# Added products in TensorE's three waits of the tail, and a new order table for the eight steps of a Mamba and FP4 feed-forward layer

### What does this kernel compute?

```python
def layer(x):                       # x: (4, 1024, 128), float32
    x = layernorm(x + mamba(x))
    x = layernorm(x + ffn(x))
    return x

def mamba(x):                       # 256 inner channels, 16 states, 4 taps
    x_main, z = split(x @ in_proj_w.T + in_proj_b)
    xc = silu(causal_depthwise_conv(x_main, conv_w) + conv_b)
    B, C, dt = split(xc @ x_proj_w.T + x_proj_b)      # 16, 16, 1
    delta = softplus(dt)
    # for each token: h = exp(A * delta) * h + delta * B * xc
    #                 y = sum over states of h * C, + D * xc
    y = y * silu(z)
    r = y @ out_proj_w.T + out_proj_b + x
    return layernorm(r) * ln_gamma + ln_beta

def fp4_linear(x, w):               # blocks of 16 along k, scale = amax / 6
    return fp4(x) @ fp4(w).T        # grid 0, .5, 1, 1.5, 2, 3, 4, 6

def ffn(x):                         # 128 -> 352 -> 128
    h = silu(fp4_linear(x, w_gate)) * fp4_linear(x, w_up)
    return fp4_linear(h, w_down)
```

### What was edited?

In the tables many pieces move by one to three slots: ScalarE's by-token products (`by_token`), the first half's rounding (`round_h`), GpSimd's selections (`select`), TensorE's rows, convolution and transposes, and on ScalarE the normalisation that writes x1 (`x1`). No piece is added or left out. In the tail a helper `turn_over` issues 128x512 float32 products of the identity and the gated tokens into a PSUM bank that nobody reads at that time: 9 behind the output projection, 3 between the transposes of the first and the second pair of quantised columns, and 7 behind the last gate and up products.

```diff
--- before.py
+++ after.py
@@ -321,17 +321,17 @@
             return r_ps if c in (CH, CH + 1) else f_ps[:, :]
 
 
-        TE_AT = dict(x1qT=0, down=(0, 1, 1, 1), gate_up=(2, 3, 6, 8), bias=5, residual=9, turn=7, rows=(8, 10),
-                     ssm=12, out_proj=(9, 9), x_tok=(13, 16), xT=17, conv0=(18, 18, 20, 20), conv1=(22, 23, 23, 25),
-                     z=(27, 28), hqT=(29, 31), down_res=30, sums_from=11, sums_lag=5)
-        AC_AT = dict(x1qT=3, gate_up=(3, 6, 8, 9), y=(7, 7), out=8, rows=10, silu_z=13, silu_gate=9, ssm=13, ln=13,
-                     x_tok=(13, 14), xT=15, conv=22, step_h=22, x1=25, order_dt=25, silu_conv=27, z=(27, 28),
-                     step_x1=27, hqT=(29, 31), by_token=(0, 5, 9, 19, 20, 24), save=(11, 15, 30))
-        VE_AT = dict(stats_out=1, mom_out=1, skip=7, gate=7, stats_r=9, mom_r=13, amax_h=(11, 12), centre=13,
-                     sum_s=15, stats_s=17, inv_h=18, mom_s=20, scaled_h=(19, 19), add_h=(22, 22), round_h=(22, 25),
-                     amax_x1=23, scaled_x1=25, add_x1=28, round_x1=29)
-        GP_AT = dict(select=(1, 3, 4, 10, 11), out=1, xb=3, hidden=(4, 4), rstd_r=6, scale_h=8, softplus=9, rstd_s=10,
-                     scale_x1=12, back_h=(13, 14), back_x1=14)
+        TE_AT = dict(x1qT=0, down=(0, 1, 1, 1), gate_up=(2, 4, 6, 8), bias=4, residual=9, turn=7, rows=(9, 10),
+                     ssm=12, out_proj=(9, 9), x_tok=(13, 16), xT=18, conv0=(19, 19, 19, 19), conv1=(22, 23, 24, 24),
+                     z=(27, 29), hqT=(28, 30), down_res=30, sums_from=11, sums_lag=5)
+        AC_AT = dict(x1qT=2, gate_up=(3, 6, 8, 9), y=(7, 7), out=8, rows=10, silu_z=13, silu_gate=9, ssm=13, ln=13,
+                     x_tok=(13, 15), xT=17, conv=21, step_h=22, x1=22, order_dt=25, silu_conv=26, z=(27, 28),
+                     step_x1=27, hqT=(27, 31), by_token=(0, 4, 8, 18, 23, 24), save=(12, 15, 27))
+        VE_AT = dict(stats_out=2, mom_out=2, skip=7, gate=7, stats_r=9, mom_r=12, amax_h=(11, 13), centre=14,
+                     sum_s=16, stats_s=17, inv_h=18, mom_s=18, scaled_h=(18, 19), add_h=(21, 23), round_h=(23, 25),
+                     amax_x1=22, scaled_x1=27, add_x1=28, round_x1=29)
+        GP_AT = dict(select=(1, 4, 4, 10, 12), out=1, xb=4, hidden=(4, 4), rstd_r=5, scale_h=8, softplus=8, rstd_s=9,
+                     scale_x1=12, back_h=(12, 13), back_x1=14)
 
         def sum_slot(h):
 
@@ -1725,6 +1725,13 @@
                 if p > 0:
                     last.then_inc(down_filled, 1)
 
+            gated_tokens = gate_z[:, LAST % 3, 0, :]
+
+            def turn_over(bank, times):
+
+                for _ in range(times):
+                    T.matmul(bank, ident[:, :], gated_tokens, start=True, stop=True)
+
             assert sum_slot(2 * N - 6) < SLOTS
             late_sum(N - 3, 1)
             x1q_transposed(LAST - 1)
@@ -1745,14 +1752,19 @@
             t_gate_up(3)
             out_proj(LAST, 0)
             out_proj(LAST, 1)
-            for c in range(CH):
-                t_hq_transposed(c)
+            turn_over(y_ps[:, 0, :], 9)
+            t_hq_transposed(0)
+            t_hq_transposed(1)
+            turn_over(y_ps[:, 0, :], 3)
+            t_hq_transposed(2)
+            t_hq_transposed(3)
             down_residual(LAST - 1)
             t_down(0)
             t_down(1)
             x1q_transposed(LAST)
             for c in range(CH):
                 t_gate_up(CH + c)
+            turn_over(dbx_ps[:, 0, :], 7)
             t_hq_transposed(CH)
             t_hq_transposed(CH + 1)
             t_down(2)
```

### What does the profiler show before the change?

The page is one execution under the profiler, slowest core; times in us unless marked ns, Lnnn a source line. Parts: engine busy times, 40 slices in busy tenths (PEclk is TensorE's granted clock), DMA queues, the critical chain, the costliest instruction groups (busy, mean ns, idle before and its releaser), DMA issues.

```text
span 596.0 us, 10546 instructions
## 1 busy us (share of the span) xinstructions
PE 540.5 (91%) x3776; PEld 443.8 (74%) x3776; DVE 478.4 (80%) x724; ACT 467.8 (78%) x850; POOL 467.7 (78%) x365
## 2 busy tenths in 40 slices
PE   6898999999999999999999999999997998796355
PEld 3366878887888797978797797879796888684234
DVE  3378989878799978998798968997799889975642
ACT  2598878699889879999799979997999686714342
POOL 1057778887998888988898979899899989895343
PEclk9999999999999999999999999999999999999587
DMA  3412231232122312122224123131113212000000
GB/s 102 182 68 75 28 150 72 91 93 87 71 91 44 135 71 89 39 90 71 89 90 107 73 71 109 10 152 71 70 39 89 93 69 89 0 2 19 0 18 18
DMA packets 21999, 43.62 MB, mean 73 GB/s; under 512 B 3025, under 2 KB 16828, under 8 KB 17852
## 3 DMA queue, kind: packets, MB, share of 16 engines
q1 hardware_dynamic: 21948, 42.96, 21.9%
HBM read 40.58 MB, written 2.37 MB: 72 GB/s over the span
## 4 chain that ended last, share of the span: by engine, by line
PE 66%; DVE 17%; ACT 7%; issue 5%; POOL 3%; DMA 1%; SPq 0%; DVEq 0%; ACTq 0%; POOLq 0%
PE dbx_ps L1463 18%; PE y_ps L1482 12%; DVE hs L1079 10%; PE f_ps L1369 5%; PE dbx_ps L1455 5%; PE gr_ps L1533 4%; ACT dA L742 3%; PE f_ps L1562 3%; PE gr_ps L1514 2%; PE f_ps L1420 2%; PE f_ps L1407 2%; DVE ff_q L1192 1%; PE gr_ps L1546 1%; PE y_ps L1491 1%; PE f_ps L1556 1%
## 5 line engine op out<-in xcount | busy, mean ns | idle before, releaser
L524 POOL TENSOR_TENSOR hc<-hs,C_rep 128x1024 f32<-128x1024 f32 x128 | 302.7, 2371 | 54.8 <-DVE hs L1079 49.6
L1463 PEld LDWEIGHTS dbx_ps<-sel_B,x_tok 128*128 128x128 f32 x1280 | 159.1, 192 | 36.7 <-DVE hs L1079 17.2
L742 ACT ACTIVATE dA<-dt_rep,A_neg 128x512 f32<-128x512 f32 x254 | 177.6, 716 | 10.0 <-DVE hs L1079 9.5
L1463 PE MATMUL dbx_ps<-sel_B,x_tok 128*128 128x128 f32 x1280 | 174.6, 280 | 9.2 <-DVE hs L1079 7.5
L1079 DVE TENSOR_TENSOR_SCAN hs<-dA,dbx_ps 128x512 f32<-128x512 f32 x128 | 153.6, 1211 | 31.3 <-PE dbx_ps L1463 25.1
L1079 DVE TENSOR_TENSOR_SCAN hs<-dA,h_last,dbx_ps 128x512 f32<-128x512 f32 x128 | 159.4, 1268 | 22.7 <-PE dbx_ps L1463 17.1
L1482 PE MATMUL y_ps<-ident,hc 128*128 128x128 f32 x1024 | 145.7, 273 | 0.3 <-POOL hc L524 0.3
L1482 PEld LDWEIGHTS y_ps<-ident,hc 128*128 128x128 f32 x1024 | 118.5, 141 | 1.0 <-POOL hc L524 0.7
L754 ACT ACTIVATE dbx_tok<-x_tok,Bdt_tok 128x256 f32<-128x256 f32 x192 | 93.5, 500 | 1.6 <-PE dbx_ps L1455 1.5
L1455 PEld LDWEIGHTS dbx_ps<-ident,dbx_tok 128*128 128x128 f32 x384 | 44.6, 140 | 34.0 <-DVE hs L1079 17.2
L1455 PE MATMUL dbx_ps<-ident,dbx_tok 128*128 128x128 f32 x384 | 58.8, 276 | 8.7 <-DVE hs L1079 7.7
(11 more groups left out here) (249 smaller groups left out, 753.1 us busy)
## 6 DMA issues: line engine op xcount, KB each, us to landing
C_rep<-C_dram SPq DMA_DIRECT2D x32, 1024.0 KB, 4.7
x_front<-in_L_attn_x_dram SPq DMA_DIRECT2D x8, 256.0 KB, 2.8
x_epi<-in_L_attn_x_dram SPq DMA_DIRECT2D x8, 256.0 KB, 3.0
dt_raw<-dt_dram SPq DMA_DIRECT2D x7, 256.0 KB, 5.6
out_dram<-out_sb SPq DMA_DIRECT2D x7, 256.0 KB, 2.5
hs<-in_L_attn_in_proj_w_dram SPq DMA_DIRECT2D x1, 256.0 KB, 2.6
C_dram<-ssm_rows SPq DMA_DIRECT2D x8, 32.0 KB, 1.6
out_dram<-out_sb SPq DMA_DIRECT2D x2, 128.0 KB, 1.8
```

Of the source, the lines that this page charges most:

```text
L524: G.tensor_tensor(hc[:, j % HC_RING, :, :], hs[:, j % H_RING, :].rearrange("p (m t) -> p m t", m=BLKS), C_rep[:, at:at + 1, :].broadcast_t ...
L742: A.activation(dA[:, j % DA_RING, m, :], dt_rep[:, :] if j else y_ps[:, 1, :], ACT.Exp, scale=A_neg[:, m, n:n + 1]).then_inc(dA_ready, 1)
L1463: last = T.matmul(dbx_ps[:, m, c * P:(c + 1) * P], x_tok[:, g % 2, c, m * P:(m + 1) * P], sel_B[:, i % SEL_RING, at + c, :], start=True, s ...
```

### How long did it take before?

| what | value |
|---|---|
| time, median of 3 | 596.53 us |
| the profiled execution's own time | 599.32 us |
| its span | 596.0 us |
| TensorE busy | 540.5 us (91%) |
| VectorE, ScalarE, GpSimd busy | 478.4, 467.8, 467.7 us |
| share of the chain that ended last | TensorE 66%, VectorE 17%, ScalarE 7% |
| last product of the output projection ends | 547.4 us |
| granted TensorE clock, 550 to 565 us | 0.50 |
| granted clock, 565 to 570 and 570 to 575 us | 0.81, 1.00 |
| granted clock, 575 to 580, 580 to 585 and 585 to 590 us | 0.72, 0.50, 0.76 |

### Did it help?

The kernel now needs 0.79% less time.

The changed kernel takes 591.88 us (median of 8 runs, 591.1 to 593.84) against 596.57 us before (8 runs, 595.42 to 598.16). The ratio is 0.9921, with a 95% interval of 0.9907 to 0.9936: 4.7 us faster, 3.8 to 5.5 by the interval. Further runs of the same kernel gave 593.11 us against 596.10 (ratio 0.9934, 0.9912 to 0.9957). A ratio comes from all the runs and not from the two medians, so a gain "by the ratio" can differ from the difference of the medians: here it is 3.9 us, against 3.0.

What follows compares the result with a forecast made beforehand. The prediction took TensorE as full in the middle steps (127.49 of 128 us busy) and its clock as limiting the tail. From 596.5 us, 2.8 less for the tail and 0.5 for the steps gave 593.2, range 589.5 to 597.0.

Steps and rivals of the forecast that it cites:

- the tail: Behind the last scan: added products hold TensorE's clock, taken at 2.8 us less.
- the steps: Eight steps' order tables: moving TensorE's products removes no work, only waits at step ends change; 0.5 us less, within 2.5 either way.
- 3.8 us less at best: Behind the last scan, clock held: 2.6 us on chain work, 1.0 in the last wait, some 0.2 on products behind it.
- the first gap: Idleness of 3.0 us between nine added products ending near 555.1 and quantised products at 558.09; clock may fall.
- the three products behind: Added products after the first quantised transposes; at half speed they would hold back the second pair's transposes by about 2 us.
- the 2.6 us: TensorE's chain work from 561.89 us to near 567, at full clock: 0.77 + 0.85 + about 0.95 us less.
- the last gap: Idleness of about 1.5 us after the seven added products near 572.3 to 578.4; the clock should hold.

### Why was the prediction right or wrong?

The forecast was 593.2 us, faster by 3.4 us, and the kernel takes 591.9 us, faster by 4.7. The direction and the range (589.5 to 597.0) held. The division of the gain did not: by the traces the steps gave 2.2 us where 0.5 was forecast, and the tail 1.6 where 2.8 was. One term was 1.7 us too small and the other 1.2 too large, so that the sum came out near is in part luck.

**Main cause.** The kernel is faster for two reasons of about equal weight: the new order tables take short waits of TensorE out of the steps, and the added products hold its clock for most of the tail. With the new tables alone the kernel took 594.20 us against 597.79 (ratio 0.9944, 3.3 us), with the added products alone 594.22 us (ratio 0.9949, 3.1 us). The tables are what the forecast missed. The prediction argued that TensorE is busy 127.49 of 128 us in the middle, so that moving its products removes no work, and gave the steps 0.5 us. That is the step that failed. It took a busy share for a lack of waits. In each middle step TensorE stood twice in front of products placed for a scan, for 0.38 and 0.26 us in one step and 0.20 and 0.32 in the next: once behind a scan that three half-tile operations of 0.88 us on VectorE had held back, once behind a scan that had waited 0.87 us for ScalarE's decay. Part of this was not written as idle time, since pipelined matmuls overlap their modelled ends. Two middle steps shrank from 129.91 to 128.23 us, 1.0 us of it in late starts of over 0.12 us and 0.7 in smaller ones, and the stretch from the first gate product to the last output projection from 439.0 to 434.1 us.

What the forecast could have read was in the chain of waits over the same stretch: before, 5.4% of it ran through VectorE's scans and 2.8% through ScalarE's decays. A chain that leaves the "full" engine shows that the engine is not what limits.

**Parts of the tables alone.** With only the three entries of VectorE's half-tile operations moved, two middle steps took 129.61 us, and the share of ScalarE's decays in the chain over them rose from 2.8 to 8.3%. With these entries and ScalarE's new table the kernel took 618.66 us, with these entries and TensorE's new table 609.54 us, against 596.10 before (one run each). There TensorE waited for ScalarE to drain a bank, up to 1.5 us at a time. So none of the three parts tried gives what the four tables give together. Which entries are needed was not isolated, and no kernel took the new tables of TensorE and ScalarE together without GpSimd's.

**A loss that was not foreseen.** In the first step the new tables are 2.7 us slower in the trace: 61.99 against 59.31 us from the first row product to the first gate product, and 61.98 with the tables alone. The first scan of the second step starts at 95.87 us there, against 92.90 with the added products alone, after waits of VectorE for placed products of up to 1.89 us. This is why 4.9 us of gain in the later steps comes out as less. Which entries lose it, no run tells.

**The tail, mechanism right.** The prediction said that the work of TensorE on the chain is paid at half clock and would cost half with the clock held, 3.8 us less at best. With the added products alone, the clock stayed at 1.00 and the tail took 47.3 us instead of 50.7: 3.4 us, and 3.1 us in the times by the ratio. It also said that the first gap keeps 3.0 us of idleness (measured 3.01), that the clock may fall there, and that the three products behind would then hold back the next transposes. In the whole change that happened in both profiles. In the first the clock was at 0.50 from 554.7 until about 558 us, the three products took 4.44 us instead of 2.74, and the tail gained 1.6 us.

**The tail, sizes off.** The products were to hold back the next transposes by about 2 us and leave 0.5 of the 2.6 us that a held clock saves there. They held them back by 1.2 us (input ready at 557.64, transposes at 558.87). From the first transposes of the quantised columns to those of x1 it took 10.48 us before, 9.17 with the fall and 8.05 without, so 1.3 of 2.4 us were left. And the statement that the last gap, of 1.5 us, should hold the clock failed in both profiles: in the first it fell at about 578.6 us, behind a gap of 1.53 us and 1.7 us of work, and the last pair's transposes took 1.33 us instead of 0.87. Expected was 2.8 us for the tail as a mean of both cases; it was 1.6 us in the traces of the whole change.

**What a fall costs.** The fall of 554.7 to 558.1 us lasted 3.4 us, the one from 578.6 to 582.0 as long. The Trainium skill, TensorE: Matmul & The Clock Gate, "Terms", prices throttled time by its missing share of the clock; by that rule, an estimate, each costs 1.7 us. The traces give less: 1.1 us for the first (9.17 against 8.05 us), and 0.6 us for the second (13.3 against 12.7 us from the third pair's transposes to the end). Where the clock held, TensorE waited 0.35 and 0.79 us for GpSimd in front of the next transposes, and that part of the fall costs nothing.

**The sum.** In the traces the tables give 2.7 - 4.9 = -2.2 us and the tail -1.6 us, together 3.8 us. The times say 4.7 (3.8 to 5.5) and, in the second set of runs, 3.9 us. The parts alone add to 6.4 us in the times by the ratios, 1.7 more than the whole; the two falls of the clock cost 1.8 us in the trace (49.1 against 47.3 us), which is as much. The profiled spans differ by 5.8 us, but 1.95 of that lies in the setup, whose code is the same: in some executions, of one and the same kernel too, it takes longer, while the clock is at 0.50 near 29 us. This late setup also colours the medians. Of two profiles with it, the span is 591.8 us for the change and 590.0 with 11 and 8 instead of 9 and 7 added products in the first and the third wait, where the clock held through both waits. Where executions are put together by their mean clock, so that the late setup is on both sides or on neither, the spans give 3.2 to 3.4 us for the added products alone, 2.8 to 3.0 for the tables alone and 3.7 us for the whole change (591.8 against 595.5 us, both with it). For the first runs of the kernel before, against which 4.7 us was measured, the mean clocks are not on record.

### What carries over to other kernels?

An engine that shows 99.6% busy can still lose more than 1% in short waits, as TensorE did here: follow the chain through one period of the loop, and compare start-to-start times of equal products with their usual price. Slots of several engines that fill and drain the same buffers form one table, and a part of a good new one can be far worse than the old one. Products that only keep the clock up stand in the way of real ones should it fall all the same (1.2 us here; shorter ones were not tried), and the gaps that they leave have to be looked at in the kernel as it finally runs: the same products left the clock up with the old tables and not with the new. And where an execution can start in two ways, compare like with like before a median is believed: the traces say that it hid a gain of 1.8 us, and it lent one to the half-tile entries.

### What did the hardware show that was not expected?

Equal gaps did not have equal effects. Behind 3.0 us of idleness the clock fell in two profiles (at about 554.7 us in one, 0.8 us after work had begun again) and stayed at 1.00 in a third; behind 1.5 us it fell in both profiles of the whole change and not with the added products alone. With gaps of 1.3 and 0.7 us it stayed at 1.00, in one profile. What decides between a fall and none behind the same gap, no run here shows. And in the setup, with the same code, the first placed product started at 27.6 to 27.7 us in three profiles and at 29.0 to 29.4 in the six others. In those six the clock was at 0.50 for a while between 26 and 32 us, and in the three it was not.
